# A routed-expert stage between two attention layers: unrolled experts, a two-bit search and one-hot tables

**Profiler page.** How to read it: one execution, slowest core, us unless ns; L and a number is a source line. 1 busy time by engine, 2 the same in 40 slices (tenths; PEclk the granted TensorE clock), 3 DMA queues, 4 the chain that set the end, 5 groups by cost and what they waited for, 6 DMA issues and landing times. The chain is left out here.

```text
span 5022.8 us, 112993 instructions
## 1 busy us (share of the span) xinstructions
PE 4447.6 (89%) x40890; PEld 2985.2 (59%) x40890; DVE 2969.9 (59%) x8237; ACT 2639.6 (53%) x6329; POOL 2574.7 (51%) x4068
## 2 busy tenths in 40 slices
PE   1799999999999999999999997388669999999999
PEld 0465565565665665665665664366436767676776
DVE  3465565565565566566566554634357777777775
ACT  1456556555555555555555553000037776767676
POOL 2467467566567557557557645011344444544452
PEclk9899999999999999999999998555589999999999
DMA  3333233333333323324324321011143434343431
GB/s 85 64 76 81 66 75 81 74 79 77 71 75 80 74 71 85 68 69 89 70 62 93 69 60 48 11 29 39 50 56 49 58 48 59 48 56 50 58 45 26
DMA packets 212461, 317.19 MB, mean 63 GB/s; under 512 B 19233, under 2 KB 159329, under 8 KB 209889
## 3 DMA queue, kind: packets, MB, share of 16 engines
q1 hardware_dynamic: 207968, 305.04, 30.4%
q0 software_dynamic: 3968, 5.25, 0.6%
HBM read 126.64 MB, written 32.57 MB: 32 GB/s over the span
## 5 line engine op out<-in xcount | busy, mean ns | idle before, releaser
L1348 POOL TENSOR_SCALAR l_prob_wo<-l_prob_wo,l_recip_g 128x128 f32<-128x128 f32 (+3 forms) x1024 | 1094.5, 1087 | 306.2 <-DVE l_recip_g L946 306.2
L1876 DVE TENSOR_REDUCE l_neg_max<-l_bank 128x1 f32<-128x512 f32 x1024 | 696.4, 687 | 360.5 <-PE l_bank L1678 348.9
L940 DVE CUSTOM_DVE_ANT_0 l_prob_wo<-l_bank,l_bias 128x128 f32<-128x128 f32 (+3 forms) x1024 | 475.8, 487 | 636.0 <-PE l_bank L648 633.5
L928 DVE TENSOR_REDUCE l_neg_max<-l_bank 128x1 f32<-128x128 f32 (+3 forms) x1024 | 493.3, 487 | 557.7 <-PE l_bank L599 552.9
L1184 ACT ACTIVATE l_prob_wo<-l_prob_wo,l_neg_max_g 128x128 f32<-128x128 f32 (+3 forms) x1024 | 571.4, 559 | 470.4 <-DVE l_neg_max_g L940 467.5
L2001 ACT ACTIVATE l_pts<-l_bank 128x512 f32<-128x512 f32 x1024 | 600.5, 597 | 316.1 <-PE l_bank L1693 308.8
L1170 ACT ACTIVATE l_pts<-l_bank 128x128 f32<-128x128 f32 (+3 forms) x1024 | 438.4, 437 | 446.4 <-PE l_bank L617 431.0
L659 PE MATMUL l_bank<-ident,l_prob_wo 128*128 128x128 f32 x2560 | 447.2, 286 | 68.0 <-POOL l_prob_wo L1348 31.6
L659 PEld LDWEIGHTS l_bank<-ident,l_prob_wo 128*128 128x128 f32 x2560 | 279.1, 141 | 339.8 <-POOL l_prob_wo L1348 181.8
L648 PE MATMUL l_bank<-l_kT,l_qT 64*128 64x128 f32 (+3 forms) x2048 | 416.7, 484 | 11.4 <-ACT l_qs L1160 11.4
L1678 PE MATMUL l_bank<-l_ks,l_qs 96*128 96x512 bf16 x1024 | 392.9, 384 | 35.6 <-DMA l_ks<-l_parts 31.8
(11 more groups left out here) (276 smaller groups left out, 9203.1 us busy)
## 6 DMA issues: line engine op xcount, KB each, us to landing
l_bias<-bias SPq DMA_DIRECT2D x128, 512.0 KB, 4.3
l_qs<-l_parts SPq DMA_DIRECT2D x384, 128.0 KB
l_ks<-l_parts SPq DMA_DIRECT2D x384, 128.0 KB
l_x<-in_x SPq DMA_DIRECT2D x32, 512.0 KB, 5.3
l_kT<-l_bias SPq DMA_DIRECT2D x128, 128.0 KB, 3.2
l_qT<-l_arena SPq DMA_DIRECT2D x128, 128.0 KB, 3.3
l_qT<-l_bias SPq DMA_DIRECT2D x128, 128.0 KB, 3.0
l_prob_wo<-in_Wo SPq DMA_DIRECT2D x16, 1024.0 KB, 4.8
```

Of the source, the lines that this page charges most:

```text
L928: nc.vector.tensor_reduce(neg_max[:, k:k + 1], S[u % 2][:, 0:(at(u)[2] + 1) * P], AX.X, ALU.max, negate=True).then_inc(s.max_ready, 1)
L940: nc.vector.tensor_tensor_reduce(prob[qt][:, i, :], G3[v % 3][:, 0:w], bias[:, g % 2, i, T - w:T], -1.0 / ROOT, 3.0e38, ALU.add, ALU.min, ...
L1348: nc.gpsimd.tensor_scalar(prob[qt][:, i, :], prob[qt][:, i, :], recip_g[:, k:k + 1], None, ALU.mult).then_inc(s.g_scaled, 1)
L1876: nc.vector.tensor_reduce(neg_max[:, n % (2 * UNITS):n % (2 * UNITS) + 1], S[n % SB][:, :], AX.X, ALU.max, negate=True).then_inc(s.max_rea ...
```

**Starting point.**

| | us |
|---|---|
| median of 3 runs | 5025.49 |
| the runs | 5014.83 to 5038.04 |
| the profiled execution | 5024.48 |
| its span, first to last instruction | 5022.8 |
| busy in the span: PE, DVE, ACT, POOL | 4447.6, 2969.9, 2639.6, 2574.7 |

**Reference program.**

```
logits = xf @ w_router                       # 8192 tokens x 8 experts
probs = softmax(logits)
g, eidx = top_k(probs, 2)                    # two experts for each token
masked[e, t] = gate of token t for expert e, or -inf
vals, idx = top_k(masked, CAP)               # the 320 largest gates of each expert
gates = where(isfinite(vals), vals, 0)
xe = xf[tok]                                 # rows of the chosen tokens, 8 x 320 x 256
h  = relu(xe[e] @ w1[e])                     # 256 -> 512
ye = (h @ w2[e]) * gates                     # 512 -> 256
y  = zeros.at[tok].add(ye)                   # added back into the tokens' rows
```

**Change tried.** The experts part is written anew as a single block without a loop and without barriers inside:

- **Search**: 15 rounds of two bits. A round tests three trial limits: three counting instructions on DVE one after the other, one product of three columns on PE, and three small steps. The 45 trial constants are written by POOL at the start, by one tiny instruction each.
- **Tables**: a slot is split into a high part (20 values) and a low part (16 values). For each expert DVE makes `is_high` (128 x 64 x 20) and `is_low` (128 x 64 x 16) in one instruction each, and `record`, the low table times token number and times gate, in two more. All are f32.
- **Choosing**: 64 f32 products per expert, weights 128 x 20, 32 columns each, all added up in one bank. ACT copies the 20 x 32 result to `table`, SP writes it to a scratch tensor `list` in memory and reads it back as one slot per partition. DVE makes the two index lists from that.
- **Experts**: all weights of all experts are loaded at the start. Row buffers are doubled. Expert e does the choosing for e + 2 in four pieces of 16 columns, and the gather for e + 2 stands right behind the scatter of e on POOL.

On PE, at the end of the loop over experts before: the last pieces of choosing, the last product with `w2`, and the end of the block (`moe_pick` is the one-hot, `moe_hT` the activations, `moe_w` an expert's weights).

The diff, cut to its core:

```diff
-        BITS = 30
+        COLS = NT * C
+        ROUNDS, TOP_BIT = 15, 28
+        LOW = 16
+        HIGH = CAP // LOW
+        AHEAD = 2
...
+                for e in range(E):
+                    sp.dma_start(w1[:, e, :, :], a["w1"][e].rearrange("(c p) f -> p c f", p=P)).then_inc(weights[e], 16)
+                    sp.dma_start(w2[:, e, :, :], a["w2"][e].rearrange("(c p) f -> p c f", p=P)).then_inc(weights[e], 16)
+                for e in range(E):
+                    sp.wait_ge(table_copied, e + 1)
+                    sp.dma_start(list_d[e].rearrange("(h l) n -> h (l n)", l=LOW), table[0:HIGH, e % 2, :]).then_inc(list_out[e], 16)
+                    sp.wait_ge(list_out[e], 16)
+                    sp.dma_start(chosen[:, e, 0:2, :], list_d[e, 0:2 * P].rearrange("(s p) n -> p s n", p=P)).then_inc(list_in[e], 16)
+                    sp.dma_start(chosen[0:sizes[2], e, 2, :], list_d[e, 2 * P:CAP]).then_inc(list_in[e], 16)
...
+                for r in range(ROUNDS):
+                    for k in range(3):
+                        nc.gpsimd.memset(bits_f[:, r, k:k + 1], float((k + 1) << (TOP_BIT - 2 * r)))
...
+                for e in range(AHEAD):
+                    gather(e)
+                for e in range(E):
+                    scatter(e)
+                    if e + AHEAD < E:
+                        gather(e + AHEAD)
...
+                def tables(e):
+                    mine = slice(e * C, (e + 1) * C)
+                    wait(dve, picked, e - 1)
+                    nc.vector.tensor_tensor(is_high[:, e % 2, :, :, :], slot_high[:, :, mine].unsqueeze(3).to_broadcast([P, NT, C, HIGH]),
+                                            highs[:, :].unsqueeze(1).unsqueeze(1).to_broadcast([P, NT, C, HIGH]), ALU.is_equal)
...
+                def indices(e):
+                    dve.wait_ge(list_in[e], 32)
...
-                with dve.Fori(0, BITS) as i:
...
+                for r in range(ROUNDS):
+                    link(nc.vector.tensor_tensor(trial[:, :], found[:, :].to_broadcast([P, 3]), bits_i[:, r, :], ALU.bitwise_or))
+                    for k in range(3):
+                        m = nc.vector.tensor_scalar((hit, equal, rank)[k][:, :], gates[:, :], trial[:, k:k + 1].bitcast(F32), 0.0, ALU.is_ge, ALU.add, accum_out=count[:, k:k + 1])
+                    m.then_inc(counted, 1)
+                    dve.wait_ge(totals, r + 1)
+                    link(nc.vector.tensor_scalar(passed[:, :], bank[r % 2][:, 0:3], float(CAP), 0.0, ALU.is_ge, ALU.add, accum_out=reached[:, 0:1]))
+                    link(nc.vector.tensor_scalar(kept[:, :], reached[:, :], bits_f[:, r, 0:1], None, ALU.mult))
+                    link(nc.vector.tensor_tensor(found[:, :], found[:, :], kept[:, :], ALU.bitwise_or))
...
+                for e in range(AHEAD):
+                    tables(e)
+                for e in range(E):
+                    indices(e)
+                    if e + AHEAD < E:
+                        tables(e + AHEAD)
...
+                    for k in range(first, last):
+                        r, c = k % NT, k // NT
+                        m = nc.tensor.matmul(bank[e % 2][0:HIGH, 0:2 * LOW], is_high[:, e % 2, r, c, :], record[:, e % 2, r, c, :, :].rearrange("p l n -> p (l n)"),
+                                             start=k == 0, stop=k == COLS - 1)
...
-        with nc.Fori(0, E) as e:
-            with nc.Block() as block:
...
+                for e in range(AHEAD):
+                    choose(e, 0, COLS)
+                for e in range(E):
+                    pe.wait_ge(gathered[e % 2], 48 * (e // 2 + 1))
+                    wait(pe, y_done, 3 * e)
...
+                    choose(e + AHEAD, 0, 16)
+                    pe.wait_ge(xeT_copied, NC * (e + 1))
+                    pe.wait_ge(weights[e], 32)
...
+                        if f < 3:
+                            choose(e + AHEAD, 16 * (f + 1), 16 * (f + 2))
...
-            nc.all_engine_barrier(sems_to_clear=range(lo, hi))
```

More of the change, by code:

```diff
@@ L127, in _, with gather @@
+                for e in range(E):
+                    sp.wait_ge(weights[e], 32)
+                    sp.wait_ge(list_in[e], 32)
             @block.gpsimd
             def _(pool):
[L129 to L131 removed]
+                def gather(e):
+                    pool.wait_ge(idx_ready, e + 1)
+                    wait(pool, xeT_ready, e - 1)
+                    for st in range(3):
+                        q = sizes[st]
+                        nc.gpsimd.indirect_dma_start(out=xe[0:q, e % 2, st, :], out_offset=None, in_=xf_d.rearrange("b t d -> (b t) d"),
+                                                     in_offset=bass.IndirectOffsetOnAxis(ap=idx_in[0:q, e, st:st + 1], axis=0)).then_inc(gathered[e % 2], 16)
@@ new lines, in scatter @@
+                def scatter(e):
+                    if e == 0:
+                        pool.wait_ge(cleared, 48)
+                    else:
+                        pool.wait_ge(added[e - 1], 48)
+                    for st in range(3):
+                        q = sizes[st]
+                        pool.wait_ge(y_done, 3 * e + st + 1)
+                        nc.gpsimd.indirect_dma_start(out=x1_d, out_offset=bass.IndirectOffsetOnAxis(ap=idx_out[0:q, e, st:st + 1], axis=0),
+                                                     in_=ye[0:q, e % 2, st, :], in_offset=None, compute_op=ALU.add).then_inc(added[e], 16)
@@ L212, in _ @@
+                pe.wait_ge(setup, 7)
+                for r in range(ROUNDS):
+                    pe.wait_ge(counted, r + 1)
+                    nc.tensor.matmul(bank[r % 2][:, 0:3], same[:, :], count[:, :], start=True, stop=True).then_inc(totals, 1)
+                pe.wait_ge(asked, 1)
                 nc.tensor.matmul(bank[1][:, 0:1], same[:, :], count[:, 0:1], start=True, stop=True)
                 nc.tensor.matmul(bank[1][:, 1:2], before[:, :], rank[:, T - 1:T], start=True, stop=True).then_inc(totals, 1)
-                pe.wait_ge(spread, 2)
+                pe.wait_ge(asked, 2)
@@ L2263, in sem_range @@
         def sem_range(numbers):
-            assert min(numbers) > max(made.num, gathered.num, added.num)
+            assert min(numbers) > made.num
             return min(numbers), max(numbers) + 1
```

320 lines of the change are left out of this document (128 added, 192 removed).

**Forecast.** The 501.8 us experts part was taken as a chain where some engine always waits, nearly all at TensorE's slow clock. Ten steps summed to 265.7 us, saving 236: 4788 us, range 4764 to 4866.

**After the run.** Run time went down by 5.4%.

| | before | after |
|---|---|---|
| median, us | 5028.48 (4 runs) | 4756.09 (4 runs) |
| the runs, us | 5014.83 to 5038.04 | 4751.93 to 4768.52 |
| the profiled execution, its span, us | 5024.48, 5022.8 | 4755.89, 4753.8 |

The ratio is 0.9462, with a 95% interval of 0.9432 to 0.9492. The forecast was 4788 us and a range of 4764 to 4866: the right direction, and 32 us too slow, just outside the range.

The account below looks back on a forecast made before the run.

Parts of the forecast that it names:

- five experts: Experts after the first that still choose: 19.6 us each at the fast clock, 97.8 in all.
- the pair: One choosing load of 20 columns plus product of 32: 0.06 us at the fast clock, 0.09 slow.
- I add 0.03 for what of the load isn't covered: Choosing on PE: 0.03 us added to the product alone, 0.031 fast or 0.059 slow, for uncovered load.
- The row of wide weights: Upper bound for a choosing pair: 0.116 us, from 16 pairs with 128 columns of weights, fast clock.
- The other bound: Lower bound for a choosing pair: 0.034 us, from 32 pairs with 32 columns of weights, fast clock.
- I take expert 0 slow until its `w2` products: First expert on PE: slow clock until its `w2` products, then fast to the end; 29.5 us.
- fast from the first list on: Rival: PE's clock fast from the first list, list 7.7 and expert 0 18.9 us; 4774 us, chance 0.10.
- the early clock: Range's lower end: clock fast from the first list, combined with a pair at 0.034 in the five experts; 4764.
- two in front: POOL's gather for e + 2 waits behind e's scatter, so truly one ahead; hidden by about 12 us.
- pairs didn't serialise: Slower rival: each choosing pair waits out the one before, a list takes 37.8 us; 5096 us, chance 0.02.
- the lists weren't late: Rival: a list's way through memory takes 20 us for 7; 4808 us, chance 0.05.
- the clock wasn't slow: Rival: choosing keeps PE's clock slow through the experts, 100 us more; 4888 us, chance 0.09.

Follow-up runs that it names:

- wide_long: Changed kernel with choosing products loading 120 columns of weights for 20 and multiplying 128 columns for 32: 4833.26 us.
- wide_weights: Changed kernel with choosing products loading 120 columns of weights for 20, products still 32 columns: 4929.22 us.
- one in front: Changed kernel with lists and gathers one expert ahead for two: 4842.63 us.
- seam_back: Changed kernel with PE waiting before each expert's transposes until the previous expert's additions land: median 4813.86 us, ratio 0.9563.
- the last version: Changed kernel with choosing in one piece, seven filling products, drains per expert, earlier third tables, gates turned during the search: 4750.93 us, 0.9459.

**Why the forecast missed.**

By its own steps, forecast and measured, in us:

| step | forecast | measured |
|---|---|---|
| start | 8.1 | 5.43 |
| search | 52.9 | 51.82 |
| slots | 14.5 | 14.01 |
| tables | 5.9 | 5.09 |
| first list | 11.5 | 5.72 |
| list and gather | 13.9 | 12.85 |
| first expert | 29.5 | 18.10 |
| five experts | 97.8 | 81.21 |
| last two | 26.0 | 24.57 |
| end | 5.6 | 9.75 |
| sum | 265.7 | 228.55 |

**The term that was mis-sized is the pair.** The step that failed is "I add 0.03 for what of the load isn't covered". The product alone, 0.031 us at the fast clock and 0.059 at the slow one, had been read rightly: measured are 0.030 and 4.00 / 77 = 0.052. Nothing had to be added, since the load hides behind the product before it. With the product alone the same sum is 4.0 us shorter for the first list, 4.0 for the first expert and 18.7 for the five, and gives 4762 us. The row of wide weights could have been scaled: 0.116 x 20 / 128 = 0.018, less than the product. The other bound, 0.034 from products of 128 columns with 32 of weights, came out right by accident, since 128 columns cost three times as much in `wide_long`. The products of that row go in turn to four strips of 32 partitions, those of `wide_long` all to one place; whether that makes the row cheap was not tried.

**The clock of the first expert was the second failure**: "I take expert 0 slow until its `w2` products". The reason given, that the clock had risen only in or after such products before, mistook the company for the cause. `wide_weights` has that company and shows why: in its second expert the clock is 0.50 through choosing and products with `w1` (3308.48 to 3325.58) and comes back in the `w2` products, the first long stretch without wide loads for choosing. The new choosing has no such loads, and the clock rose in it, 4.0 us into the first list and 5.8 us into the first expert. That is about 7 of the 11.4 us in that row. The rival "fast from the first list on" was half right: it rose there, but fell again in the wait for the gather.

**The range failed with the pair, and by a wrong sum**: 17 us and the early clock's 14 less than 4788 are 4757, not the 4764 that it gave. And its lower end put the low price into the five later experts alone, and not into the first list and the first expert, which take 6.7 us more with it (256 pairs at 0.034 for 0.06): 4751. Against it stood one error the other way: the end was forecast "as before" and took 4.15 us more, of which 3.4 are the drain: the 5.6 held that of a block with 6 transfers, and the new block has 48.

**Right were** the mechanism and the places. The round took 3.61 us (3.7 forecast), the second and third count 0.67 each. The seam is 0.65 and transposes 0.8. No later expert waits for `gathered`, and the gather "two in front" is one in truth, which one in front showed. The clock, once up, never falls between experts. The list's way took 4.9 us (3202.43 to 3207.37) for 7.0, at transfers of 2.2 to 2.5 us. The tiny writes at the start, 45 in 1.55 us, cost 0.034 us each for the 0.10 that a lone one showed. None of the slower rivals came near: pairs didn't serialise, the lists weren't late, the clock wasn't slow.

**Where the 273 us came from**, by the same steps in both kernels: the search 31 us, start and slots 6.7, and the end took 4.2 more. From the first list's start to the first transposes it is 23.66 us for 30.93 (3225.69 to 3256.62), 7.3 less:

```profile
3256.62 1.52 PE L336 MATMUL moe_bank<-ident,moe_xe 128*128 128x128 f32 x6 [1.46 <-DMA moe_xe<-xf,moe_idx_in]
```

The largest part, 233 us, lies from there to the last product: 356.5 us before, 123.9 after. Seams like those of `seam_back` are worth some 53 of it. The rest is the choosing and the clock that hangs on it, by subtraction; the 165.6 us of `wide_weights` are no measure of it, since its loads cost more than the old ones (a list of it took 25.6 us of PE, an old one 18.84).

**What to carry to other kernels.**

Price a load-and-product pair by the larger of the two columns counts, and split a one-hot so that both cost the same. Look at what PE is busy with before trusting a full busy row: in these runs stretches whose pace the loads set stayed at the slow clock, so narrow weights paid twice. What a barrier did in passing, such as draining a queue, comes due somewhere else when the barrier goes; price it from the count that it will then have.

**What the runs showed of the hardware.**

- More work can take less time: 256 pairs of 120 columns of weights in 51.22 us with 32 columns of product, at a granted clock of 0.50, and in 30.35 us with 128, where it rose to 1.00.
- Where all transfers have landed, POOL's drain costs 0.082 us for each indirect transfer since the last drain: 0.289 us after 3, 0.541 after 6, 3.812 after 46, 3.976 after 48.
- Issuing an indirect transfer mostly takes longer while DVE builds tables. Timeline of POOL in the changed kernel: four of the first gathers, beside tables from 3207.72 on, and two of a later expert with DVE idle. The third and the fifth took no longer than alone.

```profile
3208.11 2.22 POOL L163 DMA_INDIRECT moe_xe<-xf,moe_idx_in  x1 [83.68 <-DVE moe_idx_out L234]
3210.62 1.79 POOL L163 DMA_INDIRECT moe_xe<-xf,moe_idx_in  x1 [0.30 <-issue]
3212.72 0.91 POOL L163 DMA_INDIRECT moe_xe<-xf,moe_idx_in  x1 [0.31 <-issue]
...
3215.60 0.95 POOL L163 DMA_INDIRECT moe_xe<-xf,moe_idx_in  x1 [0.30 <-issue]
...
3237.97 1.02 POOL L163 DMA_INDIRECT moe_xe<-xf,moe_idx_in  x1 [0.30 <-issue]
3239.30 0.98 POOL L163 DMA_INDIRECT moe_xe<-xf,moe_idx_in  x1 [0.30 <-issue]
```

  With the third tables made earlier, in the last version, the first two took 1.25 and 0.95. An expert's second and third additions took 2.3 to 2.4 and 1.95 us beside tables, 1.56 and 1.43 in the last four experts, where DVE makes none. The Trainium skill ("GPSIMD Engine Reference", section "1. Specifications") says that GpSimd shares its way to SBUF with VectorE and that instructions with two SBUF inputs contend for it; the tables are such instructions, and most of these rows agree: four of the six first gathers took longer (1.36 to 2.22 us), two didn't.
